# All eight score units of a chunk in one step, and the row maxima turned early in the next

## What was changed

In every step but the first (g = 0), three things move.

- `scores` and `maxima` of units 6 and 7 go from the early part of the next step to the end of the same step: on TensorE behind `turn(a, 1)`, on VectorE behind `divide(a, 1)`.
- `max_parts` becomes VectorE's first work in the step, ahead of `gate_rank` for q and k. `maxT` moves on TensorE from behind `shifted(a, 5)` to the place where units 6 and 7 stood, ahead of `cross_keys` or `key_ranks`; ScalarE's copy moves with it, from behind `exps(a, 4)` to behind `exps(a, 1)` (and `x_turned`).
- `shift_in` is issued ahead of the stores of the projected parts.

No instruction is added or taken away.

```diff
--- before.py
+++ after.py
@@ -387,11 +387,13 @@
                     load_cT(s.ahead)
                 if of(s.far, 0):
                     load_x(s.far)
+                if s.turned is not None and s.g > 0:
+                    shift_in(s.turned)
                 if of(s.prep, 0):
                     put_k(s.prep)
                 if of(s.prep, 1):
                     put_q(s.prep)
-                if s.turned is not None:
+                if s.g == 0:
                     shift_in(s.turned)
                 if of(s.prep, 0):
                     put_q(s.prep)
@@ -668,6 +670,8 @@
                 exps(a, 1)
                 if of(p, 0):
                     x_turned(p)
+                if t is not None and s.g > 0:
+                    maxT(t)
                 if s.gate_end is not None:
                     gate_exp(s.gate_end)
                 if of(s.ahead, 0):
@@ -686,7 +690,7 @@
                     first_part(p, "k")
                 products(a, 0)
                 exps(a, 4)
-                if t is not None:
+                if s.g == 0:
                     maxT(t)
                 exps(a, 5)
                 if of(s.ahead, 0):
@@ -892,17 +896,13 @@
                 if s.g == 0:
                     rest(p, "k")
                     rest(p, "q")
-                    for u in range(6):
+                    for u in range(8):
                         maxima(t, u)
+                if t is not None:
+                    max_parts(t)
                 if of(p, 1):
                     gate_rank(p, "q", pa[1])
-                if t is not None:
-                    maxima(t, 6)
-                    maxima(t, 7)
-                if of(p, 1):
                     gate_rank(p, "k", pa[0])
-                if t is not None:
-                    max_parts(t)
                 if s.gate_end is not None:
                     gate_weights(s.gate_end)
                 if p is not None and s.g > 0:
@@ -938,6 +938,9 @@
                 if of(d, 1):
                     result(d)
                 divide(a, 1)
+                if m is not None:
+                    maxima(m, 6)
+                    maxima(m, 7)
             gate_rank(LAST, "o", pa[1])
             result(LAST)
 
@@ -1179,8 +1182,7 @@
                 if of(p, 1):
                     query_ranks(p)
                 if t is not None and s.g > 0:
-                    scores(t, 6)
-                    scores(t, 7)
+                    maxT(t)
                 if of(p, 0):
                     cross_keys(p)
                 if of(p, 1):
@@ -1246,6 +1248,9 @@
                 if s.gate is not None:
                     pe.wait_ge(g_dve, 1 + 15 * s.gate)
                 turn(a, 1)
+                if m is not None:
+                    scores(m, 6)
+                    scores(m, 7)
             turn_att(LAST, None)
             output_ranks(LAST)
             output(LAST)
```

## The program it belongs to

```python
# x, ctx: (128, 64, 128) f32; H = 16 heads of 8; layer 0 is cross attention, layer 1 a self attention
def layer0(x, ctx):                       # q from layernorm(x), k and v from ctx
    q, k, v = relu(LN(x) @ Wq.T), relu(ctx @ Wk.T), relu(ctx @ Wv.T)
    E = 8 ** -0.5 * einsum('bqhd,bkhd->bhqk', heads(q), heads(k))
    return x + einsum('bhqk,bkhd->bqhd', softmax(E), heads(v))
def svd_moe(y, W, U, S, V, b):            # idx, gates: top 2 of 8 experts, softmax, per batch row
    main = einsum('bsd,od->bso', y, W)
    xvs = einsum('bsd,bkrd->bksr', y, V[idx]) * S[idx][:, :, None, :]
    return main + einsum('bkso,bk->bso', einsum('bksr,bkor->bkso', xvs, U[idx]), gates) + b
def layer1(x):
    y = LN(x)                             # gates from relu(mean(y) @ gw1.T + gb1) @ gw2.T + gb2
    q, k, v = svd_moe(y, q..) * 8 ** -0.5, svd_moe(y, k..), svd_moe(y, v..)
    a = softmax(einsum('bhsd,bhtd->bhst', heads(q), heads(k)))
    return x + svd_moe(merge(einsum('bhst,bhtd->bhsd', a, heads(v))), o..)
out = layer1(layer0(x, ctx))
```

## Where the time went without the edit

| what | value |
|---|---|
| median of 3 runs (lowest to highest) | 656.19 us (654.14 to 657.72) |
| the profiled execution | 651.91 us, span 650.2 us |
| TensorE matmul busy | 602.8 us, 93% |
| TensorE matmul busy, 60 to 340 us | 272.40 of 280.00 us, granted clock 0.98 |
| TensorE matmul busy, 340 to 640 us | 293.86 of 300.00 us, granted clock 1.00 |
| VectorE / ScalarE / GpSimd busy | 471.2 us, 72% / 327.6 us, 50% / 209.2 us, 32% |
| TensorE share of the chain that ended last | 80% |

### Its profile

One profiled execution on the slowest core, in us unless ns is written; L12 is line 12 of the kernel. 1 busy time (PEld: TensorE's weight loads), 2 busy tenths in 40 slices (PEclk: granted clock), 3 DMA queues, 4 the chain that ended last, 5 costly groups with the idle time before them and its releaser, 6 DMA issues.

```text
span 650.2 us, 23583 instructions
## 1 busy us (share of the span) xinstructions
PE 602.8 (93%) x9754; PEld 435.3 (67%) x9754; DVE 471.2 (72%) x1253; ACT 327.6 (50%) x655; POOL 209.2 (32%) x323
## 2 busy tenths in 40 slices
PE   5628999999999999999999999999999999999995
PEld 2416777777777776666667667667766776676784
DVE  4835888888888887778777777576757666675753
ACT  4614788778888876645443332342333233323351
POOL 6422455554445533333212211220222022112010
PEclk9957999999999998999999999999999999999999
DMA  7994789989999887575687458546844774476111
GB/s 185 257 268 126 185 232 241 238 230 247 232 234 243 226 223 198 161 181 150 180 208 176 131 109 206 145 117 153 195 144 101 183 173 136 106 190 157 39 38 33
DMA packets 131511, 113.43 MB, mean 174 GB/s; under 512 B 17805, under 2 KB 113997, under 8 KB 128333
## 3 DMA queue, kind: packets, MB, share of 16 engines
q1 hardware_dynamic: 131206, 111.88, 67.6%
q10 hardware_dynamic: 198, 0.05, 0.1%
HBM read 64.05 MB, written 46.14 MB: 169 GB/s over the span
## 4 chain that ended last, share of the span: by engine, by line
PE 80%; DVE 5%; issue 5%; ACT 4%; DMA 3%; SPq 1%; POOL 1%; ACTq 0%; DVEq 0%
PE ps_s L1083 19%; PE ps_av L1117 10%; PE ps_s L1103 8%; PE ps_a L1022 5%; PE ps_a L1023 4%; PE ps_av L1126 3%; PE ps_a L1051 3%; PE ps_a L1066 3%; PE ps_a L1018 3%; PE ps_a L1012 2%; PE ps_a L1045 2%; PE ps_a L1030 2%; PE ps_a L1052 2%; PE ps_a L1067 2%; PE ps_a L987 2%
## 5 line engine op out<-in xcount | busy, mean ns | idle before, releaser
L633 ACT ACTIVATE prob<-ps_s 128x512 f32<-128x512 f32 x256 | 144.2, 598 | 113.7 <-PE ps_s L1103 112.4
L778 DVE TENSOR_REDUCE mx<-ps_s 128x8 f32<-128x512 f32 x256 | 164.9, 687 | 10.6 <-PE ps_s L1083 7.2
L1083 PE MATMUL ps_s<-kbd,qst 96*64 96x128 bf16 x2048 | 143.6, 294 | 12.1 <-ACT mxT L618 7.7
L1083 PEld LDWEIGHTS ps_s<-kbd,qst 96*64 96x64 bf16 x2048 | 104.3, 124 | 54.9 <-issue 37.3
L1103 PEld LDWEIGHTS ps_s<-qst,kbd 102*128 102x128 bf16 x2048 | 85.9, 117 | 44.1 <-issue 39.1
L1103 PE MATMUL ps_s<-qst,kbd 102*128 102x64 bf16 x2048 | 91.9, 199 | 11.2 <-DMA qst<-mxT 10.7
L453 POOL CAST qpart<-q_rest 128x512 bf16<-128x512 f32 x32 | 19.5, 610 | 226.7 <-DVE q_rest L756 226.7
L1117 PEld LDWEIGHTS ps_av<-prob,vbd 128*18 128x18 f32 x4096 | 60.3, 98 | 35.4 <-issue 21.1
L1117 PE MATMUL ps_av<-prob,vbd 128*18 128x64 f32 x4096 | 82.1, 221 | 0.5 <-issue 0.3
L808 DVE TENSOR_TENSOR att<-ps_av,rden 64x128 f32<-64x128 f32 x256 | 73.9, 289 | 4.8
L640 ACT COPY av_sb<-ps_av 128x512 f32<-128x512 f32 x64 | 37.5, 586 | 64.4 <-PE ps_av L1117 64.0
(11 more groups left out here) (125 smaller groups left out, 910.6 us busy)
## 6 DMA issues: line engine op xcount, KB each, us to landing
kbd<-k_parts_dram SPq DMA_DIRECT2D x64, 384.0 KB, 6.8
qst<-q_parts_dram SPq DMA_DIRECT2D x96, 256.0 KB, 5.5
k_parts_dram<-kpart SPq DMA_DIRECT2D x32, 384.0 KB, 2.6
q_parts_dram<-qpart SPq DMA_DIRECT2D x32, 384.0 KB, 3.2
k_parts_dram<-kpart SPq DMA_DIRECT2D x32, 256.0 KB, 2.8
x<-in_x_dram SPq DMA_DIRECT2D x16, 256.0 KB, 6.4
ctx_sb<-in_ctx_dram SPq DMA_DIRECT2D x16, 256.0 KB, 6.4
k_parts_dram<-kpart SPq DMA_DIRECT2D x32, 128.0 KB, 2.7
```

Source lines behind the costliest of these rows:

```text
L633: nc.scalar.activation(prob[n % 4].rearrange("p h t -> p (h t)"), s2[n % 2][:], ACT.Exp).then_inc(exp_ok, 1)
L778: nc.vector.tensor_reduce(mx[:].rearrange("q b (g j p) -> q g j b p", g=4, p=2)[:, g, :, :, couple], s1[unit % 2][:].rearrange("q (j b k) ...
L1083: last = nc.tensor.matmul(s1[unit % 2][S * a:S * a + S, 128 * j:128 * j + 128], qst[c.r][0:ROWS, h, p, :], kbd[c.r][0:ROWS, h, :, p], star ...
```

## Expected

TensorE was taken to bound the kernel. Net stands of 17 us (layer 0), 16 us (layer 1) and some 2 us in each of two steps made 37 us, taken as 35: 691 us, range 676 to 703 us.

## On the chip

The edit cost 8.5% of the run time.

The changed kernel takes 711.81 us (710.15 to 714.26, 4 runs) against 656.73 us (654.14 to 657.72, 4 runs): ratio 1.0849, with a 95% interval of 1.0811 to 1.0887. That is 55 us slower. Forecast were 691 us and at most 703: the direction held, the size did not.

A forecast was written before the change was run, and what follows sets the result against it.

The forecast's parts named there:

- The main cause: TensorE at the early turn of the maxima: it arrives before VectorE has the parts and stands; net 37 us, taken as 35.
- The size of the wait: TensorE at the turn: stands 1.7 us per layer 0 step, 1.3 per layer 1 step, before the 0.3 us credit.
- the moving of units 6 and 7: Scores and maxima of units 6 and 7, moved to the step's end: work only moved, not removed, no cost.
- the vanished wait for ScalarE's copy: TensorE's wait for ScalarE's copy of the turned maxima: goes away, 0.3 us in each of 26 steps, 7.7 us in all.
- the waits for earlier maxima: TensorE's small waits for maxima of earlier units, 2.5 us in all: may shrink while TensorE stands, so 35 us instead of 37.
- The credit of 0.3 us per step: The saved wait for ScalarE's copy, taken off TensorE's stand: 1.7 - 0.3 us in layer 0, 1.3 - 0.3 in layer 1.
- the earlier departure of the rows: Maximum rows' transfers issued earlier: brings nothing, as no steady step waits for them.
- the forecast's strongest counter-case: VectorE runs ahead and has the parts ready in time: only 7.7 us saved, 649 us; chance of faster 0.04.

## Afterwards

### Why the prediction was right in direction and too low in size

**The main cause was forecast and is shown.** The main cause of the 55 us is that TensorE now comes to the turn of the maxima before VectorE can have the parts ready, and stands. VectorE has to end the division, take two more maxima and make the parts, and TensorE's work in that time is shorter. With the turn, ScalarE's copy of it and the row transfers put back to their late places, and all eight units left in one step, the kernel took 667.6 us instead of 711.8: 44 us less. The waits for the parts went from 47.9 back to 2.3 us. The copy and the transfers are not what was gained: with the copy alone put back the kernel took 720.4 us, with the transfers alone 711.4.

**The size of the wait was right.** The prediction read it from where TensorE starts the key projection and where VectorE ends the parts: 1.7 us in layer 0, 1.3 in layer 1, some 2 in each of the two steps without a projection, about 45 us together. Measured were 1.60, 1.51 and 2.45 us; the total rose by 45.6 us, from 2.3 to 47.9. In part the total agrees by luck: layer 1 stood 0.2 us longer than read in most steps, and in three steps, 15 to 17, TensorE came late and stood only 0.32, 0.32 and 1.15 us.

The Trainium skill says in "PSUM — Partial Sum Buffer", section "Engine vs sequencer instructions", that TensorE's matmuls start and complete in program order. The trace agrees: the key projection had its operand at 229.70 us and ran only behind the turn, at 231.27.

**The step that failed is that the prediction put everything beside this wait at nothing or less.** It took the moving of units 6 and 7 as free ("work is only moved, not removed"), took the vanished wait for ScalarE's copy (7.7 us) off the bill in full, held that the waits for earlier maxima might shrink, and had no term for the granted clock. Of the 62.3 us between the two profiled spans, the waits for the parts are +45.6 us and those for the copy -7.7, as forecast. Two terms were missing: the waits of the scores for maxima, +7.2 us, and the time that TensorE's matmuls are busy, +15.4 us. By stage, the 12 steps with projections of layer 0 grew by 20.4 us where 17 were forecast, the 16 with projections of layer 1 by 32.5 where 16 were, and the last two by 8.7 where 4 were.

**Standing all eight units in one step costs by itself.** With the turn late the kernel was 12.5 us slower than before (667.6 against 655.1 us); at mean clocks of 0.966 and 0.967 the two kernels took 655.6 to 657.9 and 667.5 to 667.8 us, about 11 us apart. This is the largest piece of what the forecast lacked. What is left of the change in that kernel is the place of units 6 and 7 and the parts made first on VectorE. In its profiled execution two stretches are longer than before:

- Steps of layer 0 by 0.59 us. Units 6 and 7 had stood where TensorE otherwise waits for ScalarE's copy of the turned context (0.24 us in each of 12 steps). Another 0.23 us per step is time in which the same matmuls are busy longer at full clock (105.65 against 104.05 us in steps 2 to 8). Why they are was not taken apart.
- Steps 15 to 17 by 8.5 us together. 4.2 us of it are three waits of 1.41 us, one per step, of the scores of unit 6 for the maximum of unit 4, whose bank they need. Before the change unit 6 stood in the next step and never met this wait; the changed kernel has it too. The other 4.25 us are matmuls at a lower granted clock (0.93 against 1.00).

**The credit of 0.3 us per step was none in layer 0.** The prediction had 1.4 us net for a step of layer 0 and 1.0 us for one of layer 1. Measured are 17.07 - 15.15 = 1.92 us and 23.58 - 22.21 = 1.37 us. In layer 0 the 0.30 us came back as another wait: the scores then waited 0.31 us for VectorE's maxima, where in the kernel before they had waited in one step only (0.27 us, then 0.63). With ScalarE's copy alone put back late, the 0.30 us wait returned, the 0.31 us wait was gone, and the step was 17.07 us again. So the sum for layer 0 is 1.60 us of standing and 0.23 us of longer busy matmuls. In layer 1 the credit was real: with the copy alone put back the step rose from 23.58 to 23.95 us. There the stand was 0.2 us longer than read, and 0.16 us per step have no wait in the trace and stay unexplained.

**The granted clock.** The mean granted clock of the two profiled executions was 0.974 before and 0.954 after. Of the 15.4 us that the matmuls are busy longer, 7.3 fall in steps 15 to 17 (granted clock 0.88, before 1.00) and 4.2 in steps 29 and 30 (0.84 and 0.78, before 1.00); about 2 are in steps 1 to 11 at full clock. Low clock came with TensorE's stands. With the stand at the turn filled with spare products, steps 29 and 30 kept full clock. In steps 15 to 17 the filled kernel kept the three waits of 1.41 us, and had low clock there too. Between the medians the share of the clock is smaller: executions with a mean clock of 0.964 exist of both kernels, 657.7 us before, 710.2 and 710.9 us changed, so 53 us remain with equal mean clocks.

**TensorE's stand is not the only thing that the early turn does in layer 0.** ScalarE's copy was moved early too, and ScalarE waits at it with a key part and two exponentials behind. When the turn was moved behind the key projection, TensorE's wait in layer 0 fell from 1.60 to 0.23 us and the step by 0.18 us only; with ScalarE's copy put back late as well, the step fell by another 0.74 us, to 16.15. With the copy alone put back the step stayed at 17.07 us. Both engines' lists hold the step, and freeing one shows the other.

**What held:** the earlier departure of the rows brings nothing (711.4 us with it taken back), and the forecast's strongest counter-case, VectorE having the parts ready in time, did not come about: VectorE ended them after TensorE's arrival in all 30 steps, by 1.5 to 2.5 us in 27 of them.

### What to carry to other kernels

Before a consumer is moved earlier on an engine that works in order, take from the timeline when it will arrive there and when its input can be ready at the earliest; the difference, added over the steps, is the loss, here 46 us. Ask the same of every engine that takes part, since ScalarE stood at the same point. A wait that vanishes is a gain only if the next semaphore on that engine has slack: here 0.30 us saved per step of layer 0 came back as 0.31 us at a later wait. And price the move of work that looks badly placed, like the two late units. It may be what covers another engine's latency, and at its new place it may meet a wait of its own, as unit 6 did for the bank of unit 4.

### What the runs showed of the hardware

The clock fell to half within or just behind stands of TensorE. Windows of the changed kernel: start and end, length, busy time of each engine, granted clock, DMA share and GB/s. TensorE stood for 2.46 us ahead of the turn of the maxima, from 678.28 to 680.74 us.

```profile
671.00:676.00 5.00, 5.00 (x79) 4.57 (x78) 2.67 (x4) 0.58 (x1) 0.00 (x0) 1.00 0.00 0
676.00:680.70 4.70, 2.28 (x38) 1.80 (x36) 4.24 (x13) 1.08 (x2) 1.28 (x1) 0.90 0.21 59
680.80:684.00 3.20, 3.20 (x86) 2.92 (x87) 0.00 (x0) 1.50 (x4) 0.00 (x0) 0.50 0.05 12
684.00:688.00 4.00, 3.90 (x42) 3.31 (x40) 1.51 (x5) 2.90 (x6) 0.00 (x0) 0.67 0.03 7
688.00:692.00 4.00, 4.00 (x95) 3.55 (x95) 1.24 (x2) 0.81 (x2) 0.00 (x0) 1.00 0.00 0
```

Of the two levels, 2.4 and 1.2 GHz, TensorE had the lower one from 680.0 us, still in its stand, to 686 us, although it was busy all the time from 680.8 on. With the stand filled to 0.95 us the same place shows full clock:

```profile
677.50:681.00 3.50, 2.48 (x95) 2.09 (x95) 0.84 (x4) 1.62 (x4) 0.00 (x0) 1.00 0.03 6
```

The Trainium skill ("TensorE: Matmul & The Clock Gate", section "What's actually happening", table "The two states you'll see") has the same two levels, with half rate following idleness; these rows agree.

Shorter stands did it too, but not always. The window from 315 to 330 us holds the first wait of 1.41 us for the maximum of unit 4 in the changed kernel (at 320.32). With the turn late it holds the second of them (at 323.97), and before the change none. In this order:

```profile
315.00:330.00 15.00, 13.27 (x158) 8.40 (x157) 8.20 (x18) 3.71 (x7) 0.72 (x1) 0.77 0.71 182
315.00:330.00 15.00, 13.59 (x223) 10.04 (x222) 11.29 (x23) 5.89 (x12) 3.21 (x5) 0.89 0.83 210
315.00:330.00 15.00, 14.70 (x218) 9.08 (x217) 13.45 (x37) 7.56 (x16) 5.81 (x9) 1.00 0.65 154
```

The changed kernel and the six kernels of the experiments have 21 such waits of 1.41 us in their profiled executions, and behind 17 of them the clock was at half within 3 us. The kernel before has none of them, and its clock was 1.00 from 254 to 650 us. No run took these waits away alone, so that they are the cause is likely and not shown. The stands of 1.5 to 1.6 us at the turn mostly left the clock at 1.00: of 25 in the changed kernel, one went with a low stretch, from 587 to 592 us.
